# First attention of a four-layer block: scores two steps behind the projection, the reciprocal at the head of VectorE's next step

### What does this kernel compute?

```python
x = x + attn_a(layernorm(x)); x = x + ffn(layernorm(x))
x = x + attn_b(layernorm(x)); x = x + ffn(layernorm(x))

def attn_a(x):                       # 16 heads of 16
    q, k, v = (heads(x @ W.T + b) for W, b in ((Wq, bq), (Wk, bk), (Wv, bv)))
    q, k = elu(q) + 1, elu(k) + 1    # the feature map
    kv_cum = cumsum(einsum("bhtd,bhte->bhtde", k, v), axis=2)
    numerator = einsum("bhtd,bhtde->bhte", q, kv_cum)
    denominator = maximum(einsum("bhtd,bhtd->bht", q, cumsum(k, axis=2)), 1e-6)
    return merge(numerator / denominator[..., None]) @ Wo.T + bo
```

### What was edited?

The scores, their masks and the heads of a tile now come three steps behind its normalisation (LB = 3) and two behind its projection, and the stages behind them one step later (LC, LD, LE); `phi` and `vz` get four buffers for two. GpSimd still masks the queries (`qm`) in the step of their feature map (LM = 1), and makes the normalisation's reciprocal root first. On VectorE the maximum, the reciprocal and the product into oT go from the end of a tile's step to the head of the next one, ahead of the first mask; the normalisation's variance, V's bias and the normalisation go between the two masks, the addition of the output projection, the logits and the second variance behind the second mask, and the feature map behind that variance. On TensorE the first half's scores come directly behind the transposes, the V projection behind the q and k projection, and the output projection and the logits behind the carried part, ahead of the second half's scores. The last 18 operations of a routing turn are done in one step and not in two.

```diff
-    LX, LA, LB, LC, LD, LE = 0, 1, 2, 3, 4, 5
+    LX, LA, LM, LB, LC, LD, LE = 0, 1, 1, 3, 4, 5, 6
...
-        phi = B.sb("a_phi", [P, 2, 4, P])
+        phi = B.sb("a_phi", [P, 4, 4, P])
...
-        vz = B.sb("a_vz", [P, 2, 2 * PR, 80])
+        vz = B.sb("a_vz", [P, 4, 2 * PR, 80])
...
+                    if live(LX):
+                        i = it
+
+                        at_least(pool, ln_chain, 3 * i + 3)
+                        pool.tensor_tensor(rstd[:, par:par + 1], mv[:, par, 1:2], core.minus_half[:, :], ALU.pow).then_inc(ln_rstd, 1)
                     if live(LC):
                         i, q = it - LC, (par + LC) % 2
...
-                    if live(LX):
-                        i = it
-
-                        at_least(pool, ln_chain, 3 * i + 3)
-                        pool.tensor_tensor(rstd[:, par:par + 1], mv[:, par, 1:2], core.minus_half[:, :], ALU.pow).then_inc(ln_rstd, 1)
-                    if live(LA):
-                        i, q = it - LA, (par + LA) % 2
+                    if live(LM):
+                        i, q = it - LM, (par + LM) % 2
 
...
-                            ins = pool.tensor_tensor(qm[:, q, half, :, :], phi[:, q, half:half + 1, :].to_broadcast([P, 2, P]),
+                            ins = pool.tensor_tensor(qm[:, q, half, :, :], phi[:, (u - LM) % 4, half:half + 1, :].to_broadcast([P, 2, P]),
                                                      cst[:, C_PARITY:C_PARITY + 2].unsqueeze(2).to_broadcast([P, 2, P]), ALU.mult)
...
-                    at_least(pe, s_ready, 2 * min(max(it - LB, 0), NT) if isinstance(it, int) else 2 * (it - LB))
-                    at_least(pe, v_ready, min(it - LA, NT) if isinstance(it, int) else it - LA)
-                    if live(LC):
-                        i, q = it - LC, (par + LC) % 2
-                        at_least(pe, o_ready, i + 1)
-                        at_least(pe, x_chain, 4 * (i - 1) + 1)
-                        for k in range(KD):
-                            ins = pe.matmul(b_y, oT[:, q, k, :], wo[:, k, :], start=(k == 0), stop=(k == KD - 1))
-                        ins.then_inc(y_psum, 1)
-                    if live(LE):
...
-                            routing.count(pe, turn - 1, b_counts)
-                        for k in range(KD):
-                            ins = pe.matmul(b_logits, xrT[:, k, :], rw[:, k, :], start=(k == 0), stop=(k == KD - 1))
-                        ins.then_inc(logits_psum, 1)
+
+                    at_least(pe, s_ready, 2 * min(it - LB, NT))
+                    at_least(pe, x_chain, 4 * min(it - 1 - LC, NT - 1) + 1)
+                    at_least(pe, logits_read, it - LE)
+                    if u == (DONE + 3) % GT and live(LE + GT + 2):
...
-                        scores(i, q, 0)
+                        scores(q, (u - LB) % 4, 0)
...
                                 ins = pe.matmul(b_qk[:, P * g:P * g + P], wqk[:, k, P * g:P * g + P], turned[:, par, 0, k, :],
                                                 start=(k == 0), stop=(k == KD - 1))
                         ins.then_inc(qk_psum, 1)
+                        if live(LB):
+                            at_least(pe, s_ready, 2 * (it - LB) + 1)
+                        at_least(pe, v_ready, i)
+                        for k in range(KD):
+                            ins = pe.matmul(b_v, turned[:, par, 0, k, :], wv[:, k, :], start=(k == 0), stop=(k == KD - 1))
+                        ins.then_inc(v_psum, 1)
                     if live(LB):
                         i, q = it - LB, (par + LB) % 2
 
                         at_least(pe, o_ready, i)
                         at_least(pe, st_ready, i)
                         if (u - LB) % 8 != 0:
-                            carried(u, q)
+                            carried((u - LB) % 4)
 
                         at_least(pe, s_ready, 2 * i + 1)
-                        if live(LC):
-                            at_least(pe, x_chain, 4 * (it - LC) + 1)
-                        if live(LE):
-                            at_least(pe, logits_read, it - LE + 1)
+                        at_least(pe, v_ready, min(it - LA + 1, NT))
+                    if live(LC):
+                        i, q = it - LC, (par + LC) % 2
+                        at_least(pe, o_ready, i + 1)
+                        for k in range(KD):
+                            ins = pe.matmul(b_y, oT[:, q, k, :], wo[:, k, :], start=(k == 0), stop=(k == KD - 1))
+                        ins.then_inc(y_psum, 1)
+                    if live(LE):
+                        i = it - LE
+                        at_least(pe, xrT_ready, i + 1)
                         if u == DONE + 2 and live(LE + GT + 1):
...
+                            routing.count(pe, turn - 1, b_counts)
+                        for k in range(KD):
+                            ins = pe.matmul(b_logits, xrT[:, k, :], rw[:, k, :], start=(k == 0), stop=(k == KD - 1))
+                        ins.then_inc(logits_psum, 1)
+                    if live(LB):
+                        i, q = it - LB, (par + LB) % 2
+                        scores(q, (u - LB) % 4, 1)
...
-                    if live(LA):
-                        i, q = it - LA, (par + LA) % 2
-                        if not live(LB):
-                            if live(LC):
-                                at_least(pe, x_chain, 4 * (it - LC) + 1)
-                        at_least(pe, v_ready, i)
-                        for k in range(KD):
-                            ins = pe.matmul(b_v, turned[:, par, 0, k, :], wv[:, k, :], start=(k == 0), stop=(k == KD - 1))
-                        ins.then_inc(v_psum, 1)
...
                     if u == DONE + 1 and k < 4 and live(LE + GT):
                         routing.vector(dve, turn - 1, routing.CHOOSE[8 + k])
                     if u == DONE + 2 and k >= 4 and live(LE + GT + 1):
-                        routing.vector(dve, turn - 1, routing.PLACE[k - 4])
-                    if u == DONE + 3 and k < 10 and live(LE + GT + 2):
-                        routing.vector(dve, turn - 1, routing.PLACE[8 + k])
+                        for n in routing.PLACE[18 * (k - 4) // 8:18 * (k - 3) // 8]:
+                            routing.vector(dve, turn - 1, n)
 
...
                     route(0, u, turn, live)
+                    if live(LC):
+                        i, q = it - LC, (par + LC) % 2
+                        dve.wait_ge(o_psum, i + 1)
+                        dve.tensor_scalar(den[:, :], b_o[:, 256:512], DEN_EPS, None, ALU.max).then_inc(o_chain, 1)
+                        dve.wait_ge(o_chain, 2 * i + 1)
+                        dve.reciprocal(rec[:, :], den[:, :]).then_inc(o_chain, 1)
+                        dve.wait_ge(o_chain, 2 * i + 2)
+
+                        at_least(dve, y_psum, i - 1)
+                        dve.tensor_tensor(oT[:, q, :, :].rearrange("p k t -> p (k t)"), b_o[:, 0:256], rec[:, :], ALU.mult).then_inc(o_ready, 1)
+                    route(1, u, turn, live)
                     if live(LB):
                         mask(it - LB, 0)
-                    route(1, u, turn, live)
+                    route(2, u, turn, live)
+                    if live(LX):
+                        if isinstance(it, int) and it in (0, 5):
+
+                            dve.wait_ge(x_here, 16 if it == 0 else 64)
+                        variance(x[:, it, :], stats[:, par, :], mv[:, par, :], ln_chain, 3 * it)
+                    route(3, u, turn, live)
                     if live(LC):
-                        i, q = it - LC, (par + LC) % 2
...
                         dve.tensor_tensor(x[:, i, :], x[:, i, :], bias_o[:, :], ALU.add).then_inc(biased, 1)
-                        dve.wait_ge(y_psum, i + 1)
-                        at_least(dve, biased, i + 1)
+                    if live(LA):
...
+                        at_least(dve, v_psum, i + 1)
...
+                        dve.tensor_tensor(vz[:, (u - LA) % 4, :, 0:64].rearrange("p a (c e) -> p a c e", c=4)[:, :, 0:4:3, :],
+                                          b_v.rearrange("p (a c e) -> p a c e", a=2 * PR, c=2),
+                                          bias_v[:, :].rearrange("p (a c e) -> p a c e", a=2 * PR, c=2), ALU.add).then_inc(v_ready, 1)
+                    if live(LX):
...
+                        dve.tensor_scalar(xln[:, par, :], x[:, it, :], mv[:, par, 0:1], rstd[:, par:par + 1],
+                                          ALU.subtract, ALU.mult).then_inc(xln_ready, 1)
+
+                    if live(LC):
+                        dve.wait_ge(y_psum, it - LC + 1)
+                    if live(LE):
+                        dve.wait_ge(logits_psum, it - LE + 1)
+                    if live(LB):
+                        mask(it - LB, 1)
+                    if live(LC):
+                        i = it - LC
+                        dve.wait_ge(biased, i + 1)
                         dve.tensor_tensor(x[:, i, :], x[:, i, :], b_y, ALU.add).then_inc(x_chain, 1)
```

(135 more changed lines are left out.)

2 lines of the change are left out of this document (removed).

### What did one profiled run look like?

One profiled execution on the slowest core, in us unless ns is written; L12 is line 12 of the kernel. 1 busy time (PEld: TensorE's weight loads), 2 busy tenths in 40 slices (PEclk: granted clock), 3 DMA queues, 4 the chain that ended last, 5 costly groups with the idle time before them and its releaser, 6 DMA issues. The chain is left out here.

```text
span 2168.1 us, 48173 instructions
## 1 busy us (share of the span) xinstructions
PE 1891.7 (87%) x19420; PEld 1678.7 (77%) x19420; DVE 1184.6 (55%) x2980; ACT 775.1 (36%) x1337; POOL 844.4 (39%) x670
## 2 busy tenths in 40 slices
PE   5888888729999999958999988988982899999998
PEld 4666666529999999955865865865762899999998
DVE  4777877724455444425466566566462544455443
ACT  2222222115555445523322332332230544555443
POOL 2212333355555665531101321321303465555564
PEclk9999999959999999978996997997985899999999
DMA  9500001133445544351000000000101544444542
GB/s 366 214 12 22 31 34 34 47 138 87 118 126 131 131 123 104 89 114 53 3 1 20 27 16 20 27 16 20 42 11 49 147 125 105 120 115 128 131 119 25
DMA packets 108583, 175.70 MB, mean 81 GB/s; under 512 B 13824, under 2 KB 89088, under 8 KB 106368
## 3 DMA queue, kind: packets, MB, share of 16 engines
q1 hardware_dynamic: 79232, 135.32, 18.7%
q0 software_dynamic: 29184, 38.03, 9.3%
HBM read 104.31 MB, written 69.01 MB: 80 GB/s over the span
## 5 line engine op out<-in xcount | busy, mean ns | idle before, releaser
L990 ACT ACTIVATE f_e_h<-psum,expert_b 128x640 f32<-128x640 f32 x128 | 101.9, 796 | 225.8 <-PE psum L945 225.8
L990 ACT ACTIVATE g_e_h<-psum,expert_b 128x640 f32<-128x640 f32 x128 | 101.9, 796 | 224.7 <-PE psum L945 224.7
L960 PE MATMUL psum<-g_e_w_high,g_e_hT_low 128*128 128x256 f32 x640 | 179.2, 280 | 0.0
L960 PE MATMUL psum<-f_e_w_high,f_e_hT_low 128*128 128x256 f32 x640 | 179.2, 280 | 0.0
L958 PE MATMUL psum<-f_e_w_high,f_e_hT_high 128*128 128x256 f32 x640 | 179.2, 280 | 0.0
L959 PE MATMUL psum<-f_e_w_low,f_e_hT_high 128*128 128x256 f32 x640 | 179.2, 280 | 0.0
L958 PE MATMUL psum<-g_e_w_high,g_e_hT_high 128*128 128x256 f32 x640 | 179.2, 280 | 0.0
L959 PE MATMUL psum<-g_e_w_low,g_e_hT_high 128*128 128x256 f32 x640 | 179.2, 280 | 0.0
L943 PE MATMUL psum<-f_e_tokT_high,f_e_w_high 128*128 128x320 f32 x512 | 163.4, 319 | 1.5 <-DVE f_e_tokT_low L1021 1.5
L943 PE MATMUL psum<-g_e_tokT_high,g_e_w_high 128*128 128x320 f32 x512 | 162.9, 318 | 1.5 <-issue 1.5
L944 PE MATMUL psum<-f_e_tokT_low,f_e_w_high 128*128 128x320 f32 x512 | 159.4, 311 | 0.0
(11 more groups left out here) (283 smaller groups left out, 5190.7 us busy)
## 6 DMA issues: line engine op xcount, KB each, us to landing
expert_w<-in_w SPq DMA_DIRECT2D x64, 1024.0 KB, 8.1
slots_dram<-a_zero SPq DMA_DIRECT2D x2, 10400.0 KB, 47.0
f_e_tok<-slots_dram SPq DMA_DIRECT2D x16, 650.0 KB, 9.4
g_e_tok<-slots_dram SPq DMA_DIRECT2D x16, 650.0 KB, 9.3
x_tokens_a<-in_x SPq DMA_DIRECT2D x4, 1024.0 KB, 10.2
x_middle<-x_tokens_a SPq DMA_DIRECT2D x8, 512.0 KB, 3.3
out<-x_tokens_b SPq DMA_DIRECT2D x8, 512.0 KB, 2.9
x_tokens_b<-x_middle SPq DMA_DIRECT2D x3, 1024.0 KB, 10.9
```

The costliest lines, as they stand in the source:

```text
L960: ins = pe.matmul(out, low, w2_high[:, v, c, :], start=False, stop=(c == KF - 1))
L990: act.activation(h[:, c % RING, :].rearrange("p (a b) -> p a b", a=2), psum[:, 2 * (c % 2):2 * (c % 2) + 2, 0:HALF], ACT.Gelu, bias=b1b[:, ...
```

### How fast was the old version?

| | us |
|---|---|
| median of 3 runs | 2172.93 (2167.07 to 2173.95) |
| the profiled execution, its time | 2169.91 |
| its span | 2168.1 |
| TensorE busy in the span | 1891.7 (87%) |
| VectorE busy in the span | 1184.6 (55%) |
| output projection, first and last start | 37.3 and 425.5 |
| in 270 to 324 us (54.00): TensorE busy, VectorE busy | 43.86, 40.97 |
| output projection in two steps that follow each other, start | 300.45 and 312.49 |

### What was expected?

Bound by VectorE and TensorE taking turns in the first attention's settled steps, near 12.0 us: 2172.9 - 2 (settled steps) + 5 (fill) = about 2176 us, range 2153 to 2191; chances 0.28 faster, 0.42 same, 0.30 slower.

### What happened to the run time?

Run time went up by 3.2%.

The changed kernel took 2242.13 us (median of 4, 2238.94 to 2248.16) against 2172.65 us: a ratio of 1.0325, 95% interval 1.0302 to 1.0347. It is 70 us slower; the forecast was 2176 us.

What follows compares the result with a forecast made beforehand.

Steps and rivals of the forecast that it cites:

- the ring: Settled step of the first attention, VectorE and TensorE taking turns: 12.04 us before, forecast to stay near 12.0 us.
- The wait moves to the second mask: First attention, settled step: VectorE's 2.08 us idle ahead of the first mask becomes about 2.0 to 2.1 us at the second.
- V costs about 0.75 us, like the output projection, in a chain of 4.1 us: TensorE between the masks: V projection 0.75 us, carried part 1.00, output projection to scores 2.09, hand-over 0.25; 4.1 us.
- V and the carried part (1.00 us) keep the durations that they have at full clock: TensorE between the masks: unstated assumption that V stays about 0.75 us and the carried part 1.00 us behind the moved wait.
- VectorE's own work is the same 9.96 us in another order: VectorE in a settled step: the change removes no work, so 9.96 us of the 12.04 us stay work.
- Fill 5 us: Start and end of the first attention's pipeline: 38 steps for 37, the added one without scores and heads, about 5 us.
- Routing 0 to 3 us: Routing's 18 last operations, all in one step behind the second mask, may add 0 to 3 us in three turns.
- The named way to slower: Output projection waits for V's bias on VectorE; 0.4 us late lengthens 29 steps by 12 us, to about 2188 us.

### Why was the forecast wrong?

The forecast was 2176 us, no change: VectorE's idle 2 us would only move from the first mask to the second, one step of fill would cost 5 us, and 0 to 3 us of routing. Measured were 2242 us, 70 more. The main cause is in two parts of about equal size. TensorE's granted clock fell to half behind the wait that the change put ahead of the V projection: with that wait filled by matmuls whose result nothing used, and nothing else changed, the kernel took 2213 us, 29 less. And the ring, the chain of VectorE's and TensorE's work and waits that makes up a step, is about 1.0 us longer in a step also at full clock, 12.57 us for 11.56, which over 31 steps is 31 us. Routing and the loop's end are third: with the last 18 routing operations over two steps and VectorE's loop unrolled the kernel took 2233.6 us, 8.5 less.

- *The wait moves to the second mask.* Right in kind: TensorE's chain of V, carried part, output projection, logits and scores stands between the masks, and VectorE idles there. At full clock the wait is 2.36 to 2.42 us; 2.0 to 2.1 were forecast, and 2.08 stood at the first mask before.
- *V costs about 0.75 us, like the output projection, in a chain of 4.1 us.* This term was too small, and no run shows 0.75: from the start of V to the next matmuls the kernel before has 0.97 us, from the start of the output projection 0.94. Behind a wait the carried part starts 1.06 us after V begins. Those 0.31 us more are nearly all of the difference between the forecast 4.1 and the 4.4 that the chain takes from mask to mask.
- *V and the carried part (1.00 us) keep the durations that they have at full clock.* This was assumed without a word; it failed, and it cost most together with the next step. TensorE's wait was 1.67 us long before the output projection in most steps, and is 2.2 us or more before V in the 21 steps of 29 in which V was slow. There the granted clock fell to 0.50 (1.2 of 2.4 GHz), V took up to 2.08 us for 1.13, the carried part up to 1.93 for 1.08, and since both lie in the ring, a settled step took about 14.15 us for 12.57. Three steps of the kernel before already showed this, behind waits of 2.26 to 2.62 us (projection 1.47 to 2.05 us for 1.10). Some steps with waits of 2.2 to 2.6 us stayed at full clock, and with another order on VectorE waits of 1.9 to 2.0 us were followed by half clock, so the length of the wait alone does not tell which step is hit; what does stays open. The Trainium skill, "TensorE: Matmul & The Clock Gate", Part 1 (The HAM clock gate), says that half rate is the default and activity releases it; the trace agrees, with 0.50 behind the waits and 1.00 when the wait was filled.
- *VectorE's own work is the same 9.96 us in another order.* This failed too. The 9.96 is itself misread: it is a step of 12.04 us, which holds 2.57 us of waiting at the loop's end, less the 2.08 of the step behind it; a settled step of the kernel before is 11.57 less 2.08, or 9.49. And the order was not free. Before, GpSimd's reciprocal root for the router's normalisation was done while VectorE did the other variance, a mask and the first normalisation; now only the feature map covers it, and the root takes 0.97 us for 0.57 beside it. VectorE waits 0.44 us and then takes 0.69 us for 0.41 beside GpSimd's masking of the queries. With the longer wait at the second mask (2.36 to 2.42 us for 2.08) that is 0.44 + 0.28 + 0.28 to 0.34, or 1.00 to 1.06 us, the 1.0 us by which the step at full clock is longer. With the state update ahead of the normalisation and the feature map behind it the root took 0.55, the normalisation 0.41, and the step at full clock 12.20 us. The Trainium skill, "SBUF — State Buffer", Who interferes with whom, says that a VectorE instruction with two inputs in SBUF contends with a GpSimd instruction that reads SBUF, and that the port pair they share is an exclusive lock. The trace agrees: the feature map ends at 116.12 us and the root, begun at 115.56, at 116.53.
- *Fill 5 us.* About right: the first reciprocal starts 3.2 us later, the part behind the last is 1.5 us longer, within the 13 us by which that part differs between the runs.
- *Routing 0 to 3 us.* Too small: 8.5 us by the run, which undid the loop as well. The forecast did not see that the end of VectorE's loop, 3.09 us without an instruction, now lies ahead of the reciprocal, with no wait for TensorE to hide in; before, it lay ahead of the first mask, where VectorE waited for TensorE in every step, and made that mask 0.5 to 0.8 us late.
- *The named way to slower*, a late addition of V's bias that lengthens each step by 0.4 us to 2188 us, was not what happened: the output projection waits for that addition only in the three steps whose tile begins another sequence and has no carried part, 0.72 us each.

What the runs leave: with the wait filled, the state update ahead of the normalisation, and the routing over two steps on an unrolled VectorE, all together, the kernel took 2193 us, 0.9% (0.6 to 1.2) over the kernel before. That rest is mainly the ring at full clock, 12.37 us for 11.56, by waits of 2.59 and 0.40 us for 2.08. Of the 0.81 us, 0.17 comes with the unrolling: with VectorE's loop unrolled the second mask starts 0.31 us behind the end of the scores, for 0.15 in the loop. That V adds to the ring what it takes between the masks is shown by the run with more matmuls than the wait could hold, where V began 0.58 us later, took 0.10 less, and the step was 0.48 longer; no run took V out of the ring.

### What carries over to other kernels?

When a change moves a wait of TensorE, ask what stands behind the wait and whether it lies on the ring: a wait of the same length can cost nothing or nearly double the operations behind it, and here the kernel before already showed three such steps. When operations of VectorE are put in another order, list for each small GpSimd result what used to cover it, and price the two engines' operations that will now run side by side. Read an operation's price from its start to the start of the next, in a step that is like its neighbours: here one term stood in no row, and the step that was read held a loop's end.

### What did the runs show of the hardware that was not expected?

- TensorE's granted clock was 0.50 in V of the 14.17 us step, and adding about 1.9 us of unused matmuls a step made the kernel 29 us faster (1.0325 to 1.0192 of the kernel before).
- Four matmuls of 128 x 256 in float32 take 0.96 us to the start of the carried part when they follow others, 1.06 behind a wait, both at full clock.
- A one-column reciprocal root on GpSimd took 0.97 us for 0.57 beside VectorE's feature map.
- The end of VectorE's loop left it without an instruction for 3.09 us.
- In VectorE's unrolled steps the second mask starts 0.12, 0.20 and 0.31 us behind the end of the scores where no, one and two more semaphore waits stand ahead of it; in the looped steps, with two, it is 0.15. Why the loop is quicker there is not shown.
